# Operand rows of a cross-attention kernel laid at 64a+8d+n instead of n-major, with a second key-part buffer

### What does this kernel compute?

```python
x = x + xattn(layernorm(x), ctx, ctx, Wq, Wk, Wv, Wfc, bfc)      # x, ctx: 64 x 64 x 256
x = x + ffn(layernorm(x), gate_w, w1, w2, sw1, sw2, sw3)
# in xattn:
qh = (q @ Wq.T).reshape(N, S, 32, 8).transpose(0, 2, 1, 3)
kh = jnp.repeat((k @ Wk.T).reshape(N, S, 8, 8).transpose(0, 2, 1, 3), 4, axis=1)
score = jnp.einsum('bhqd,bhkd->bhqk', qh, kh) / math.sqrt(8)
attn = jax.nn.softmax(score, axis=-1)
...
```

### Which lines change?

Row n, a, d of the operands moves from row 16n+8a+d to row 64a+8d+n, so one transfer for each operand and product writes 16 rows that lie eight apart; the loads of several query parts in one transfer are split into one for each product. Two products, keys and queries, are loaded in each of the quarters 0 to 2, and the unused rows in quarter 3. The rows of the maxima move to 6, 7, 14 and 15. The key parts get two buffers, with a store semaphore each.

```diff
-LOADS = 16 * (3 + len(K_PART) + 1)
+LOADS = 16 * (2 * len(K_PART) + 2)
...
-        k_parts = sb("k_parts", [KV, 3, 2 * CHUNK + P], BF16)
+        k_parts = sb("k_parts", [KV, 2, 3, 2 * CHUNK + P], BF16)
...
             def load_operands(c, quarters):
...
-                        load(q_op[b], io.q_dram, 0, 0, 3)
-                    elif quarter == 1:
-                        load(k_op[b], io.k_dram, 0, 0, 1)
-                        load(k_op[b], io.k_dram, 1, 0, 1)
-                        load(k_op[b], io.k_dram, 2, 0, 1)
-                        if c < BUFFERS:
-                            sp.dma_start(k_op[b][ROWS * MAX_ROW:]..., io.k_rest).then_inc(rest_in[b], 16)
-                            unused = q_op[b][ROWS * MAX_ROW:]
-                        else:
-                            unused = q_op[b][ROWS * MAX_ROW::HEAD_DIM]
-                        sp.dma_start(unused..., io.q_rest[0:unused.shape[0]]).then_inc(qkv_in[b], 16)
-                    elif quarter == 2:
-                        load(q_op[b], io.q_dram, 3, 0, 2)
-                    else:
-                        load(k_op[b], io.k_dram, 3, 1, 1)
-                        load(k_op[b], io.k_dram, 4, 1, 1)
-                        load(k_op[b], io.k_dram, 5, 2, 1)
-                        load(q_op[b], io.q_dram, 5, 0, 1)
+                    if quarter == CHUNK_TILES - 1:
+                        for n in range(MAX_ROW, HEAD_DIM):
+                            if c < BUFFERS:
+                                sp.dma_start(k_op[b][n::HEAD_DIM]..., io.k_rest).then_inc(rest_in[b], 16)
+                                unused = q_op[b][n::HEAD_DIM]
+                            else:
+                                unused = q_op[b][n::SEQ]
+                            sp.dma_start(unused..., io.q_rest[0:unused.shape[0]]).then_inc(qkv_in[b], 16)
+                        continue
+                    for n in range(2 * quarter, 2 * quarter + 2):
+                        for op, of, part in ((k_op[b], io.k_dram, K_PART[n]), (q_op[b], io.q_dram, Q_PART[n])):
+                            sp.dma_start(op[n::HEAD_DIM].rearrange("p h i n -> p (h i n)"),
+                                         of[c:c + 1, part].rearrange("c a (d h) n -> (c a d) (h n)", d=HEAD_DIM)
+                                         ).then_inc(qkv_in[b], 16)
...
             def large_keys(c):
                 act.wait_ge(kv_done, c + 1)
-                if c >= 1:
-                    act.wait_ge(k_stored, STORED * c)
+                if c >= 2:
+                    act.wait_ge(k_stored[c % 2], STORED * (c // 2))
```

More of the change, by code:

```diff
@@ L60 @@
 LEAD, V_CHUNKS, SCRATCH_TILE = 3, 4, 16
-ROWS = 2 * HEAD_DIM
 class Shared:
@@ L153, in v_ps, with k_part @@
             return ps[:, 0:CHUNK_TILES * KV].rearrange("p (i d) -> p i d", i=CHUNK_TILES)
-        def k_part(t):
-            halves = k_parts[:, t].rearrange("p (a r) -> p a r", a=2)[:, :, 0:CHUNK]
+        def k_part(c, t):
+            halves = k_parts[:, c % 2, t].rearrange("p (a r) -> p a r", a=2)[:, :, 0:CHUNK]
             return halves.rearrange("p a (i n) -> p a i n", i=CHUNK_TILES)[:, :, :, 0:SEQ]
@@ L190, in attention_phase @@
         v_zeroed, blocks_set, half_set = sem("v_zeroed"), sem("blocks_set"), sem("half_set")
-        q_stored, k_stored = [sem(f"q_stored{b}") for b in range(2)], sem("k_stored")
+        q_stored, k_stored = [[sem(f"{n}_stored{b}") for b in range(2)] for n in "qk"]
         qkv_in = [sem(f"qkv_in{b}") for b in range(BUFFERS)]
@@ L232, in store_keys @@
                     sp.dma_start(io.k_dram[c:c + 1, t].rearrange("c a p n -> p (c a) n"),
-                                 k_parts[:, t, 0:2 * CHUNK].rearrange("p (a n) -> p a n", a=2)
-                                 ).then_inc(k_stored, 16)
+                                 k_parts[:, c % 2, t, 0:2 * CHUNK].rearrange("p (a n) -> p a n", a=2)
+                                 ).then_inc(k_stored[c % 2], 16)
             def load_operands(c, quarters):
                 b = c % BUFFERS
[L240 to L243, removed]
                 for quarter in quarters:
@@ L247, in load_operands @@
                         sp.wait_ge(q_stored[c % 2], STORED * (c // 2 + 1))
-                        sp.wait_ge(k_stored, STORED * (c + 1))
+                        sp.wait_ge(k_stored[c % 2], STORED * (c // 2 + 1))
                         if c >= BUFFERS:
                             sp.wait_ge(shifted_done, UNITS * CHUNK_TILES * (c - BUFFERS + 1))
-                        load(q_op[b], io.q_dram, 0, 0, 3)
-                    elif quarter == 1:
-                        load(k_op[b], io.k_dram, 0, 0, 1)
-                        load(k_op[b], io.k_dram, 1, 0, 1)
-                        load(k_op[b], io.k_dram, 2, 0, 1)
-                        if c < BUFFERS:
-                            sp.dma_start(k_op[b][ROWS * MAX_ROW:].rearrange("p g i n -> p (g i n)"), io.k_rest
-                                         ).then_inc(rest_in[b], 16)
-                            unused = q_op[b][ROWS * MAX_ROW:]
-                        else:
-                            unused = q_op[b][ROWS * MAX_ROW::HEAD_DIM]
-                        sp.dma_start(unused.rearrange("p h i n -> p (h i n)"), io.q_rest[0:unused.shape[0]]
-                                     ).then_inc(qkv_in[b], 16)
-                    elif quarter == 2:
-                        load(q_op[b], io.q_dram, 3, 0, 2)
-                    else:
-                        load(k_op[b], io.k_dram, 3, 1, 1)
-                        load(k_op[b], io.k_dram, 4, 1, 1)
-                        load(k_op[b], io.k_dram, 5, 2, 1)
-                        load(q_op[b], io.q_dram, 5, 0, 1)
@@ new lines, in load_operands @@
+                    if quarter == CHUNK_TILES - 1:
+                        for n in range(MAX_ROW, HEAD_DIM):
+                            if c < BUFFERS:
+                                sp.dma_start(k_op[b][n::HEAD_DIM].rearrange("p g i n -> p (g i n)"), io.k_rest
+                                             ).then_inc(rest_in[b], 16)
+                                unused = q_op[b][n::HEAD_DIM]
+                            else:
+                                unused = q_op[b][n::SEQ]
+                            sp.dma_start(unused.rearrange("p h i n -> p (h i n)"), io.q_rest[0:unused.shape[0]]
+                                         ).then_inc(qkv_in[b], 16)
+                        continue
@@ L275, in place_maxima @@
                 for n in range(4):
-                    row = ROWS * (MAX_ROW + n // 2) + HEAD_DIM * (n % 2)
+                    row = MAX_ROW + n // 2 + SEQ * (n % 2)
                     sp.dma_start(q_op[b][row:row + 1, :, i, :],
@@ L360, in small_keys @@
                 pool.wait_ge(k2_ready, c + 1)
-                nc.gpsimd.tensor_tensor(k_part(2), by_batch(k_rest[:]), k_part(1), ALU.subtract
+                nc.gpsimd.tensor_tensor(k_part(c, 2), by_batch(k_rest[:]), k_part(c, 1), ALU.subtract
                                         ).then_inc(k3_ready, 1)
@@ L383, in _ @@
             deviation(0)
-            nc.gpsimd.memset(k_parts[:].rearrange("p t n -> p (t n)").bitcast(F32), 0.0).then_inc(k_zeroed, 1)
+            nc.gpsimd.memset(k_parts[:].rearrange("p b t n -> p (b t n)").bitcast(F32), 0.0).then_inc(k_zeroed, 1)
             for op in v_op:
@@ L480, in scores @@
                 if us[0] == 0 and i == 0:
-                    pe.wait_ge(rest_in[b], 16)
+                    pe.wait_ge(rest_in[b], 32)
                     pe.wait_ge(qkv_in[b], LOADS * (p // (CHUNK_TILES * BUFFERS) + 1))
@@ L644, in large_keys @@
                 act.wait_ge(kv_done, c + 1)
-                if c >= 1:
-                    act.wait_ge(k_stored, STORED * c)
+                if c >= 2:
+                    act.wait_ge(k_stored[c % 2], STORED * (c // 2))
                 else:
                     act.wait_ge(k_zeroed, 1)
-                nc.scalar.activation(k_part(0), by_batch(kv_ps(c)[0:KV, :]), ACT.Copy).then_inc(k1_ready, 1)
+                nc.scalar.activation(k_part(c, 0), by_batch(kv_ps(c)[0:KV, :]), ACT.Copy).then_inc(k1_ready, 1)
                 if c >= 1:
@@ L656, in middle_keys @@
                 act.wait_ge(k_rest_ready, c + 1)
-                nc.scalar.activation(k_part(1), by_batch(k_rest[:]), ACT.Copy).then_inc(k2_ready, 1)
+                nc.scalar.activation(k_part(c, 1), by_batch(k_rest[:]), ACT.Copy).then_inc(k2_ready, 1)
             def copy_max(p):
@@ L764, in rest_of_keys @@
                     dve.wait_ge(k3_ready, c)
-                nc.vector.tensor_tensor(by_batch(k_rest[:]), by_batch(kv_ps(c)[0:KV, :]), k_part(0),
+                nc.vector.tensor_tensor(by_batch(k_rest[:]), by_batch(kv_ps(c)[0:KV, :]), k_part(c, 0),
                                         ALU.subtract).then_inc(k_rest_ready, 1)
@@ L1541 @@
     token = _np.arange(P)
-    k_rest = _np.zeros((2, 2, HEAD_DIM, GROUPS * CHUNK_TILES, 2, SEQ), _np.uint16)
```

(7 more changed lines are left out.)

### What did one profiled run look like?

How to read it: one execution, slowest core, us unless ns; L and a number is a source line. 1 busy time by engine, 2 the same in 40 slices (tenths; PEclk the granted TensorE clock), 3 DMA queues, 4 the chain that set the end, 5 groups by cost and what they waited for, 6 DMA issues and landing times. The chain is left out here.

```text
span 683.7 us, 12239 instructions
## 1 busy us (share of the span) xinstructions
PE 534.4 (78%) x3190; PEld 350.4 (51%) x3191; DVE 349.2 (51%) x1001; ACT 270.2 (40%) x665; POOL 273.6 (40%) x332
## 2 busy tenths in 40 slices
PE   3753199999999799859306999089999999999950
PEld 2322046656566466534104776067767766767630
DVE  2324167887778688610671434024444444444388
ACT  2632056767766466624202333023333333333310
POOL 6452016455454234340046777613333333333400
PEclk9975679999999999979856999679999999999995
DMA  7599997886877730037014443223323232323298
GB/s 234 139 152 210 199 198 162 199 142 145 175 119 146 132 43 10 3 141 200 0 46 150 159 147 130 101 70 94 108 92 108 92 106 93 106 93 100 81 396 292
DMA packets 51366, 90.89 MB, mean 133 GB/s; under 512 B 11409, under 2 KB 41361, under 8 KB 49361
## 3 DMA queue, kind: packets, MB, share of 16 engines
q1 hardware_dynamic: 42333, 63.34, 40.0%
q0 software_dynamic: 8992, 27.05, 10.8%
HBM read 54.40 MB, written 32.28 MB: 127 GB/s over the span
## 5 line engine op out<-in xcount | busy, mean ns | idle before, releaser
L1364 PE MATMUL f_up_ps<-w_up,f_x_t 128*128 (+1 forms) x412 | 143.7, 472 | 0.5 <-ACT f_x_t L1395 0.5
L1303 POOL DMA_INDIRECT token_y<-f_y,f_y_rows x71 | 68.0, 957 | 131.9 <-DVE f_y L1438 128.7
L793 DVE TENSOR_REDUCE row_max<-score_ps 128x8 f32<-128x512 f32 x128 | 84.4, 682 | 6.1 <-PE score_ps L488 5.2
L1419 DVE TENSOR_TENSOR f_act<-f_up_ps,f_gated 128x176 f32<-128x176 f32 x103 | 35.2, 342 | 101.5 <-ACT f_gated L1402 101.4
L1364 PEld LDWEIGHTS f_up_ps<-w_up,f_x_t 128*128 128x128 f32 x412 | 71.1, 193 | 25.5 <-issue 1.2
L670 ACT ACTIVATE probs<-shift_ps 128x512 f32<-128x512 f32 x128 | 72.9, 595 | 26.7 <-PE shift_ps L508 26.6
L1402 ACT ACTIVATE f_gated<-f_up_ps 128x176 f32<-128x176 f32 x103 | 32.7, 318 | 98.1 <-PE f_up_ps L1364 98.1
L1327 PE MATMUL f_xt_ps<-ident,f_x_in 128*128 128x128 f32 x190 | 37.2, 278 | 42.2 <-DMA f_x_in<-xn_all 21.9
L1383 PE MATMUL f_y_ps<-w_down,f_act_t 88*128 (+1 forms) x206 | 64.0, 392 | 5.8 <-issue 5.6
L1279 POOL DMA_INDIRECT sorted_x<-xn_all,row x56 | 53.9, 963 | 19.7 <-issue 16.2
L1327 PEld LDWEIGHTS f_xt_ps<-ident,f_x_in 128*128 128x128 f32 x190 | 27.0, 143 | 67.9 <-DMA f_x_in<-xn_all 22.3
(11 more groups left out here) (153 smaller groups left out, 863.9 us busy)
## 6 DMA issues: line engine op xcount, KB each, us to landing
f_x_in<-sorted_x SPq DMA_DIRECT2D x71, 128.5 KB, 2.1
f_chosen<-token_y POOLq DMA_DIRECT2D x8, 1024.0 KB, 14.1
q_dram<-q_parts SPq DMA_DIRECT2D x24, 256.0 KB, 5.5
q_op<-q_dram SPq DMA_DIRECT2D x8, 768.0 KB
k_op<-k_dram SPq DMA_DIRECT2D x48, 128.0 KB
x_sb<-in_x SPq DMA_DIRECT2D x8, 512.0 KB, 8.8
xn_all<-in_ctx_t SPq DMA_DIRECT2D x8, 512.0 KB, 9.3
q_op<-q_dram SPq DMA_DIRECT2D x8, 512.0 KB
```

The costliest lines, as they stand in the source:

```text
L793: nc.vector.reduce_max(row_max[:, p % 2, 8 * u:8 * u + 8], score_ps[u % 2][:].rearrange("p (n t) -> p n t", t=SEQ), AX.X).then_inc(max_rea ...
L1303: nc.gpsimd.indirect_dma_start(io.token_y, bass.IndirectOffsetOnAxis(ap=y_rows[k % WAYS][:], axis=0), y_sb[k % WAYS][:], None).then_inc(y_ ...
L1364: last = nc.tensor.matmul(up_ps[b][:], x_t[b][:, h], w_up[:, h, e, :], start=(h == 0), stop=(h == HALVES - 1))
```

### What were the times without the change?

| | before |
|---|---|
| median of 3 runs | 686.75 us |
| the profiled execution's own time | 685.56 us |
| its span | 683.7 us |
| TensorE busy | 534.4 us (78%) |
| VectorE busy | 349.2 us (51%) |
| ScalarE busy | 270.2 us (40%) |
| GpSimd busy | 273.6 us (40%) |
| hardware DMA queue (SyncE's), share of 16 engines' span | 40.0%, 63.34 MB |

### What was predicted before the run?

The prediction took attention's long stretch as bound by TensorE and the start before it by transfers. Two sets of operand loads at 5 us each, the key buffer adding nothing, gave 687 less 9 to 10: 678 us, range 671 to 686.

### Faster or slower?

Run time went down by 2.6%.

After the change the kernel takes 668.66 us (median of 4 runs, 666.52 to 670.46) against 686.36 us for the kernel before, run beside it (median of 4): a ratio of 0.9736, 95% interval 0.9699 to 0.9772.

The account below looks back on a forecast made before the run.

Parts of the forecast that it names:

- The start is bound by transfers: Start, before 97 us: transfers bound it; chunk 1's loads wait for its stores, x behind them holds VectorE until 82.3 us.
- two sets of operand loads in series gain 5 us each: Start, chunk 0's and chunk 1's operand loads: spaced rows save 5 us for each set, 10 us in all.
- The 40% of the gap: Start, 58.8 to 82.3 us: 23.5 us against about 11 at 328 GB/s; 40% of that gap taken, 5 us per set.
- The second key buffer adds nothing: Start: it removes ScalarE's 12.2 us wait for chunk 1's key stores, but the second tile still waits for x; adds nothing.
- Faster transfers buy nothing in the loop: Long stretch, 97 to 240 us: TensorE is busy 135 of 143 us, DMA engines at 0.79; faster transfers gain nothing.
- The strongest way to end slower: Loop: shifted product waits 3 us for maxima rows in five chunks, start gains nothing; about 700 us, slower at 0.06.
- Rows eight apart recover part of the gap to 328 GB/s: Start, operand loads: 169 GB/s between 62 and 75 us against 328 into all partitions; rows eight apart should recover part.

### Why was the prediction right about the start and missed half of the gain?

The main cause of the 17.7 us is the spacing of the rows that one operand transfer writes: it makes the operand loads faster, which brings about 10 us at the start, and it takes away a wait late in the loop, which brings 5.25 us more. With 16 neighbouring rows a transfer the operand loads of the first chunk run at 109 GB/s with the DMA engines full; in the kernel before, which also has transfers of 32 and 48 neighbouring rows, at 139; with rows eight apart at 220. With everything else as changed and the rows put back side by side, the kernel takes 720.08 us instead of 668.66. The other two parts of the change bring nothing clear of the noise: the second key buffer alone gives 686.84 us against 687.2 beside it, the change without it 670.6, and the change with the order of loads of before 667.57. No run had the spacing alone, without both of the others.

Point by point:

- *The start is bound by transfers, and two sets of operand loads in series gain 5 us each.* Right in cause, and right in size. Chunk 1's loads follow chunk 0's 23.5 us after instead of 29.1, which is 5.6 us less; the load of x that VectorE waits for, queued behind them, then lands 19.0 us after chunk 1's first load instead of 23.55, 4.5 us less. TensorE is 9.8 us ahead at the second tile, where 10 were forecast. The 40% of the gap that the forecast took had no row behind it, so the size was a good guess, and its closeness is in part luck. Another 0.7 us, by the third tile, were in no term: TensorE did the same matmuls there at a granted clock of 0.79 instead of 0.61.

- *The second key buffer adds nothing.* Right, as far as the runs can tell. Alone it lets the first tile's maxima come 6.9 us earlier, but the second tile waits for x until the same time.

- *Faster transfers buy nothing in the loop, because TensorE is busy there 135 of 143 us.* This is the step that failed: the loop's gain was put at nothing, and it was about 6 us. The 7.6 us in which TensorE was idle were taken for a floor. Most of what could be won sat in one place: the tile that ends at 240 us took 10.41 us where its neighbours take 5.15, because the shifted product waited 3.54 us for four small maxima rows queued behind a 768 KB operand load, and then ran part of the tile at a lower clock. With faster loads the tile takes 5.16 us. That step is 5.25 us, the largest part of the miss: 3.71 us up to the shifted product and 1.54 us behind it, at a granted clock of 0.54 instead of 1.00. About 1 us more comes from three other tiles. With the rows spaced but the order of before, so that the same 768 KB stand ahead of the maxima rows, the wait is 0.61 us; so it is mostly the speed of the load and not its place that closed it. With neighbouring rows, at 109 GB/s, the same wait appears 11 times and costs TensorE 19.7 us.

- *The strongest way to end slower: with 768 KB loaded in three slots of four, the maxima rows come late by 3 us in each chunk.* The mechanism exists, but on the other side: it had already been at work in the kernel before, and the change removed it; with the change no matmul waits for these rows. The forecast counted it only as a risk of the change, though the profile page of the kernel before has it in the line of the shifted product (4.2 us idle, 4.0 of them ended by the maxima rows).

- *Rows eight apart recover part of the gap to 328 GB/s, the rate of transfers into all partitions.* Right: 220, from 139. The Trainium skill's page "SBUF — State Buffer", section on the DMA port swizzle, has 16 neighbouring rows on 4 ports at about 104 to 109 GB/s and 8 ports at 189 to 218. The traces agree with both within 1%: 109 GB/s for neighbours, 219 for rows two apart and 220 for rows eight apart, which by that page's formula reach 8 ports each. No run here shows the ports themselves.

What stays open is whether the lower clock came from the wait: the granted clock averaged 0.64 of full over the 4.8 us behind the 3.54 us of waiting, between full (2.4 GHz) and half (1.2 GHz), and 1.00 behind the wait of 0.61 us. No run has the long wait without the lower clock.

### What carries over to other kernels?

When a transfer writes few partitions, compare its bytes per second at a full DMA share with that of a transfer that fills all partitions; if it is far lower, space the rows out before splitting or reordering the transfers. A stage in which the main engine is 95% busy is not a stage without gain: list its tiles one by one, and look at the one that takes twice as long. Small transfers that a product waits for should be judged by what is queued ahead of them: four rows of 4 KB issued behind 768 KB took a median of 7.4 us to land with neighbouring rows, and 3.6 us behind the same 768 KB with rows eight apart.

### What did the runs show of the hardware that was not expected?

Rows two apart do as well as rows eight apart: 219 against 220 GB/s, and 670.32 against 668.66 us with overlapping intervals. Rows side by side have half of the rate, 109 GB/s. The kernel before, which loads 48 and 32 neighbouring rows in some of its transfers, has 139; with all operand loads split into 16 neighbouring rows, the second buffer and the changed order, it became a kernel of 720 us instead of 687.

Behind the 3.54 us of waiting TensorE's granted clock was lower. The stretch behind the wait, in the kernel before:

```profile
235.40:240.20 4.80, 4.78 (x38) 3.25 (x38) 3.58 (x11) 2.66 (x5) 0.80 (x2) 0.64 0.43 83
```

Its clock is 0.64 on average, while in the 5.6 us ahead of it, which hold the wait, it was 1.00. With 11 such waits in the loop, where each transfer writes 16 neighbouring rows, the clock from 108 to 240 us averages 0.95; in the changed kernel, which has none, it is 1.00 from 97 to 240 us.
